# Row sums of whole score tiles added on Pool, and begins rearranged, in a feed-forward / attention / feed-forward kernel

**Profile.** How to read it: one execution, slowest core, us unless ns; L and a number is a source line. 1 busy time by engine, 2 the same in 40 slices (tenths; PEclk the granted TensorE clock), 3 DMA queues, 4 the chain that set the end, 5 groups by cost and what they waited for, 6 DMA issues and landing times.

```text
span 2700.3 us, 40685 instructions; the slowest of 8 cores (2691.1 to 2700.3 us)
## 1 busy us (share of the span) xinstructions
PE 2623.3 (97%) x12554; PEld 1169.8 (43%) x12554; DVE 1530.3 (57%) x2257; ACT 1115.3 (41%) x1824; POOL 418.7 (16%) x530
## 2 busy tenths in 40 slices
PE   6999999999999999999999999999999999999999
PEld 2444444444444344444444444444444443444444
DVE  6478459643343746844953963684434447487433
ACT  4432333356667433133233324333666763322411
POOL 3020013111112302101200300230111132030000
PEclk9999999999999999999999999999999999999999
DMA  7835545211001264863784464341100104547444
GB/s 215 241 116 174 184 124 146 32 30 19 17 2 48 79 217 135 253 205 128 226 248 154 133 199 166 115 116 29 32 1 17 48 2 148 183 147 229 167 134 143
DMA packets 75308, 337.74 MB, mean 125 GB/s; under 512 B 8160, under 2 KB 23776, under 8 KB 42336
## 3 DMA queue, kind: packets, MB, share of 16 engines
q1 hardware_dynamic: 60352, 297.07, 35.6%
q0 software_dynamic: 14208, 37.75, 6.2%
q10 hardware_dynamic: 544, 0.32, 0.0%
HBM read 334.85 MB, written 17.04 MB: 130 GB/s over the span
## 4 chain that ended last, share of the span: by engine, by line
PE 87%; DVE 5%; issue 4%; POOL 2%; ACT 1%; DMA 1%; DVEq 0%; ACTq 0%; POOLq 0%; SPq 0%
PE ps L583 31%; PE ps L603 28%; PE ps L666 8%; PE ps L713 5%; PE ps L725 4%; PE ps L662 4%; PE ps L633 3%; DVE wb L1117 1%; PE ps L738 1%; DVE tB L1043 1%; PE ps L741 1%; POOL sqt L1398 1%; DMA xn<-wall 0%; ACT pb L987 0%; DVE tB L1068 0%
## 5 line engine op out<-in xcount | busy, mean ns | idle before, releaser
L1117 DVE SCALAR_TENSOR_TENSOR wb<-ev,oddc,xn 128x512 bf16<-128x512 bf16 x976 | 717.0, 799 | 401.0 <-PE ps L583 278.0
L583 PE MATMUL ps<-xn,wb 128*128 128x512 bf16 x4096 | 890.1, 379 | 13.7 <-DVE wb L1117 8.7
L603 PE MATMUL ps<-arena,wb 128*128 128x512 bf16 x4096 | 893.3, 379 | 0.0
L583 PEld LDWEIGHTS ps<-xn,wb 128*128 128x128 bf16 x4096 | 400.4, 98 | 502.0 <-issue 24.7
L603 PEld LDWEIGHTS ps<-arena,wb 128*128 128x128 bf16 x4096 | 400.6, 98 | 483.1 <-issue 1.1
L886 ACT ACTIVATE arena<-ps,small 128x512 bf16<-128x512 f32 x512 | 350.4, 688 | 517.4 <-PE ps L583 517.2
L987 ACT ACTIVATE pb<-ps,negm 128x512 bf16<-128x512 f32 (+3 forms) x640 | 371.3, 622 | 190.2 <-PE ps L713 186.8
L896 ACT ACTIVATE pb<-ps,b2half 128x512 f32<-128x512 f32 x128 | 87.9, 687 | 530.7 <-PE ps L603 530.7
L666 PE MATMUL ps<-xn,wb 128*128 128x512 bf16 x1024 | 253.4, 382 | 0.9 <-DVE arena L1234 0.6
L1181 DVE TENSOR_TENSOR R<-R,pb 128x512 f32<-128x512 f32 x128 | 90.5, 707 | 253.1 <-ACT pb L896 253.1
L713 PE MATMUL ps<-arena 128*128 128x512 bf16 (+3 forms) x640 | 221.1, 349 | 8.6 <-ACT pb L987 4.6
(11 more groups left out here) (120 smaller groups left out, 1529.9 us busy)
## 6 DMA issues: line engine op xcount, KB each, us to landing
xn<-wall SPq DMA_DIRECT2D x256, 1024.0 KB, 6.3
wb<-wall POOLq DMA_DIRECT2D x16, 1024.0 KB, 9.0
ev<-evd SPq DMA_DIRECT2D x122, 128.0 KB, 6.6
outT<-R POOLq DMA_DIRECT2D x24, 512.0 KB, 7.1
R<-xT SPq DMA_DIRECT2D x16, 512.0 KB, 10.0
R<-xT POOLq DMA_DIRECT2D x16, 512.0 KB, 10.0
outT<-R SPq DMA_DIRECT2D x16, 256.0 KB, 6.2
evd<-sqt ACTq DMA_DIRECT2D x5, 32.0 KB, 1.6
```

Of the source, the lines that this page charges most:

```text
L583: m = pe.matmul(ps[i][:, :], wt[:, cc * 512 + i * 128: cc * 512 + (i + 1) * 128], xsl(st, cc, n0), start=(cc == 0), stop=(cc == CC - 1))
L603: m = pe.matmul(ps[b][:, :], wt[:, k * 128:(k + 1) * 128], h_act(k // 4 + 8 * (k % 4), nh), start=(k == 0), stop=(k == HC - 1))
L1117: i = dve.scalar_tensor_tensor(wb[n % 3][:, cc * 512:(cc + 1) * 512], even_place(n)[:, :], odd[:, i0 * 8 + cc: i0 * 8 + cc + 1], F[half][: ...
```

**Starting point.**

- time, median of 3: 2700.82 us (2700.41 to 2702.25)
- the profiled execution: 2701.84 us, span of its slowest core 2700.3 us
- TensorE busy: 2623.3 us (97%)
- VectorE busy: 1530.3 us (57%)
- ScalarE busy: 1115.3 us (41%)
- Pool busy: 418.7 us (16%)
- granted TensorE clock, mean of each core: 0.998 to 1.0
- chain that ended last: TensorE 87%, VectorE 5%, issue 4%, Pool 2%, ScalarE 1%, DMA 1%

**Computes.**

```python
x = x + 0.5 * ffn(layernorm(x))
x = x + attn(layernorm(x))
x = x + 0.5 * ffn(layernorm(x))        # the same weights again

def attn(x, gamma, w_qkv, w_out):      # x: (16, 2048, 1024), 8 heads of 128
    l2 = sqrt(sum(x * x, axis=-1, keepdims=True))
    q, k, v = heads(x / maximum(l2, 1e-12) * 32 * gamma @ w_qkv.T)
    sim = (q * 128**-0.5) @ k.T        # causal mask
    return softmax(sim) @ v @ w_out.T

def ffn(x, W1, b1, W2, b2, scale):     # 1024 -> 4096 -> 1024
    lt = x[:, 1:17]; even, odd = lt[:, ::2], lt[:, 1::2]
    m1 = outer(even[:, :4], odd[:, :4]); m2 = outer(even[:, 4:], odd[:, 4:])
    h = gelu(x @ W1.T + scale * x @ m1.T + b1)
    return h @ W2.T + scale * h @ m2.T + b2
```

**Patch.**

1. In units of 12 and 16 tiles (but not the last head's 16) Pool adds up the exponentials of the tiles left of the diagonal in f32 (`rowsum`); VectorE splits this sum into two bf16 halves, and TensorE adds the halves and the four diagonal tiles in one full-width accumulation. `rowsum` lies on the two `ev` buffers. The last head's 16-tile unit sums all its tiles with full-width matmuls.
2. A score tile's slot in the ring is free again when Pool has added it and its value product is done.
3. `HALVES` puts more projection halves into the units of 12 and 16 tiles and fewer into those of 4 and 8; the part-0 output projections come after all projections.
4. At the kernel's start TensorE runs matmuls on a constant (`warm`), and squares of the second block come earlier.
5. Before f2 the first slab's even row, its two halves and the normalizations are ordered anew, and the token rows and normalization sums use other banks and buffers.

```diff
-for _h in range(5, HEADS):
-    LATER += [(kind, _h, nb) for kind in "qk" for nb in range(4)]
-    LATER += [PART0.pop(0) for _ in range((4, 4, 2)[_h - 5])]
-LATER += PART0
-HALVES = [(6, 6, 6, 6)] + [(6, 4, 5, 5)] * 5 + [(6, 5, 5, 2), (3, 3, 8, 8)]
+LATER += [(kind, h, nb) for h in range(5, HEADS) for kind in "qk" for nb in range(4)] + PART0
+HALVES = [(4, 5, 8, 8)] + [(3, 3, 6, 8)] * 5 + [(3, 3, 5, 7), (2, 3, 8, 8)]
...
+def added(h, qb):
+    return qb == 2 or (qb == 3 and h < HEADS - 1)
...
             o.add(("pv", h, qb, kt, gi, ui), 0.25)
...
-            if kt % 4 == 3:
+            if added(h, qb) and kt == 4 * qb + 1:
+                o.items.append(("split", h, qb, ui))
+            if kt % 4 == 3 and (kt >= 4 * qb or not added(h, qb)):
                 o.add(("sum", h, qb, kt // 4, gi, ui), 0.25)
...
+ADD_OF = {i[4]: i[4] + (i[3] == 0) for i in SCHED if i[0] == "pv" and added(i[1], i[2]) and i[3] < 4 * i[2]}
...
# TensorE, start
+            def warm(count):
+                for _ in range(count):
+                    pe.matmul(ps[0][:, :], meanb[:, :], shi, start=True, stop=True)
...
+            warm(14)        # ahead of all; then 16, 3 and 6 in start()
...
# TensorE, row sums
+                        if added(h, qb):
+                            pe.wait_ge(g["hi"].sem, g["hi"].at((seq, ui)))
+                            pe.wait_ge(g["lo"].sem, g["lo"].at((seq, ui)))
+                            pe.matmul(ps[5][:, :], onesb[:, :], hi, start=True, stop=False)
+                            pe.matmul(ps[5][:, :], onesb[:, :], lo, start=False, stop=False)
                         for j in range(4):
...
-                            if not gathered(qb):
-                                m = pe.matmul(ps[5][:, w0:512], onesb[:, :], pb[:, p0 + w0:p0 + 512], ...
-                            else:
-                                m = pe.matmul(ps[5][32 * j:32 * j + 32, w0:512], onesb[:, 0:32], ...
+                            m = pe.matmul(ps[5][:, w0:512], onesb[:, :], pb[:, p0 + w0:p0 + 512],
+                                          start=(kt == 0), stop=(kt == 4 * qb + 3))
...
# TensorE, before f2
-                    if n == 12:
+                    if n == 10:
                         even_row(USE_NO[("w1", "f2", seq, 0, 0)])
...
# ScalarE, exponentials
                         if gi >= 8:
-                            act.wait_ge(g["rs_mm"].sem, g["rs_mm"].at((seq,) + SUM_OF[gi - 8]))
+                            if gi - 8 in ADD_OF:
+                                act.wait_ge(g["rowacc"].sem, g["rowacc"].at((seq, ADD_OF[gi - 8])))
+                                act.wait_ge(g["pv_mm"].sem, g["pv_mm"].at((seq, gi - 8)))
+                            else:
+                                act.wait_ge(g["rs_mm"].sem, g["rs_mm"].at((seq,) + SUM_OF[gi - 8]))
...
# VectorE, before f2
+                    if (qb, oc) == (1, 5):
+                        make(slab, 0)
...
                     if (qb, oc) == (3, 2):
-                        make(slab, 0)
-                make(slab, 1)
+                        make(slab, 1)
...
# Pool, behind the masks of diagonal tiles in the same list
+                    elif what == "s" and added(item[1], item[2]) and item[3] > 0:
...
+                        pool.wait_ge(g["exp"].sem, g["exp"].at((seq, gi)))
+                        if kt == 1:
+                            if held.get("rowsum"):
+                                pool.wait_ge(g["lo"].sem, g["lo"].at(held["rowsum"]))
...
+                            i = pool.tensor_add(rowsum, pb[:, p0:p0 + 512], pb[:, p1:p1 + 512])
+                        else:
+                            pool.wait_ge(g["rowacc"].sem, g["rowacc"].at((seq, gi - 1)))
+                            i = pool.tensor_add(rowsum, rowsum, pb[:, p1:p1 + 512])
+                        i.then_inc(g["rowacc"].sem, g["rowacc"].up((seq, gi)))
```

More of the change, by code:

```diff
@@ L65 @@
     "sq", "musq", "lnv", "rstd", "lt_ev", "odd", "gelu", "w2_ev", "proj_ev", "proj_evd", "nsq", "bnd_mm", "nmask", "nln", "nsqrt", "exp", "b2h",
-    "add", "var", "sub", "xnd", "res", "nmax", "nprod", "nneg", "recip", "hi", "lo", "comb", "take", "oaev", "mask", "tsub", "tok", "lq_ev", "addp", "ope", "resp", "resa", "wbt",
+    "add", "var", "sub", "xnd", "res", "nmax", "nprod", "nneg", "recip", "hi", "lo", "rowacc", "take", "oaev", "mask", "tsub", "tok", "lq_ev", "addp", "ope", "resp", "resa", "wbt",
     "cst", "warm", "mcopy", "subp", "xnp", "sqa", "shi", "slo",
@@ L174, in tail_on_pool @@
     return qb == 2 or (qb == 3 and oc % 2 == 1)
-def gathered(qb):
-    return qb >= 2
+def added(h, qb):
+    return qb == 2 or (qb == 3 and h < HEADS - 1)
 class Order:
@@ L206, in hurry @@
         self.items += [item for t, item in sorted(self.due, key=lambda d: d[0])
-                       if item[0] in ("comb", "tail") and item[3] == ui]
-        self.due = [d for d in self.due if not (d[1][0] in ("comb", "tail") and d[1][3] == ui)]
+                       if item[0] == "tail" and item[3] == ui]
+        self.due = [d for d in self.due if not (d[1][0] == "tail" and d[1][3] == ui)]
     def add(self, item, time):
@@ L269, in attn_order @@
                 put += 1
[L270 to L274, removed]
-        else:
-            o.items.append(("tail", h, qb, ui))
-            o.after(2.0, ("out", h, qb, ui))
+        o.items.append(("tail", h, qb, ui))
+        o.after(2.0, ("out", h, qb, ui))
     assert not later and not scored
@@ L286 @@
 SUM_OF = {i[4]: (i[5], i[3] // 4) for i in SCHED if i[0] == "pv"}
+ADD_OF = {i[4]: i[4] + (i[3] == 0) for i in SCHED if i[0] == "pv" and added(i[1], i[2]) and i[3] < 4 * i[2]}
+LAST_ADD = {i[5]: i[4] for i in SCHED if i[0] == "pv" and added(i[1], i[2]) and i[3] == 4 * i[2] - 1}
 LAST_G = {i[5]: i[4] for i in SCHED if i[0] == "pv"}
@@ L319, in emit @@
         pb = sb("pb", [128, 4096], BF16)
-        ev = [sb(f"ev{i}", [128, 512], BF16) for i in range(2)]
+        evs = sb("evs", [128, 1024], BF16)
+        ev = [evs[:, 512 * i:512 * (i + 1)] for i in range(2)]
+        rowsum = evs[:, :].bitcast(F32)
         tkf = sb("tkf", [128, 128], F32)
@@ L329, in emit @@
         meanf = sb("meanf", [128, 128], F32)
-        partb = sb("partb", [128, 128], BF16)
         tri = sb("tri", [128, 128], BF16)
@@ L345, in emit @@
         ps = [ctx.enter_context(nc.psum_tensor(f"ps{i}", [128, 512], F32)) for i in range(8)]
-        p7b = ps[7][:, :].bitcast(BF16)
+        token_bank = {"f1": 7, "f2": 4}
+        token_rows = {st: ps[b][0:16, :].bitcast(BF16) for st, b in token_bank.items()}
         g = {}
@@ L404, in ln_places @@
         def ln_places(st, n0):
+            if (st, n0) == ("f2", 0):
+                return rstd, tA, ps[7], 6, 7
+            if (st, n0) == ("f2", 512):
+                return tC, tC, tC, 7, 5
             if n0 % NT == 0:
-                return rstd if (st, n0) == ("f2", 0) else tB, tA, rstd, 6, 7
+                return tB, tA, rstd, 6, 7
             return tC, tC, tC, 5, 4 if (st, n0) == ("at", 1536) else 7
@@ L436, in even_place @@
         def even_place(n):
-            return ps[even_bank(n)] if even_on_pe(n) else ev[n % 2]
+            return ps[even_bank(n)][:, :] if even_on_pe(n) else ev[n % 2]
         def lt_place(st, seq):
@@ L506, in ln_square @@
                 pe.matmul(ps[b][:, :], meanb[:, :], sq_place(st, seq, n0, cc), start=(cc == 0), stop=(cc == CC - 1)).then_inc(g["sq_mm"].sem, g["sq_mm"].up((k, cc)))
-                freed[b] = ("var", k)
+                freed[b] = ("xnd", (st, seq, n0, CC - 1)) if (st, n0) == ("f2", 0) else ("var", k)
             def ln_four(st, seq, n0, half):
@@ L522, in turn_tokens @@
                 pe.wait_ge(g["tok"].sem, g["tok"].at((st, seq)))
-                bank_free(7)
+                bank_free(token_bank[st])
                 for cc in range(CC):
-                    i = pe.transpose(p7b[0:16, cc * 128:(cc + 1) * 128], tk[:, cc * 16:(cc + 1) * 16], ident[:, :])
+                    i = pe.transpose(token_rows[st][:, cc * 128:(cc + 1) * 128], tk[:, cc * 16:(cc + 1) * 16], ident[:, :])
                 i.then_inc(g["tr_mm"].sem, g["tr_mm"].up((st, seq)))
-                freed[7] = ("lq_ev", (st, seq))
+                freed[token_bank[st]] = ("lq_ev", (st, seq))
             def even_row(n):
@@ L546, in w2_side @@
                         ln_four(*k, 0)
-                    if n == n1 + 1 and t == 2:
+                    if n == n1 + 1 and t == 3:
                         ln_four(*k, 1)
                 if st == "f1" and ti == 1:
-                    for n0, half in {(11, 1): ((1024, 0),), (13, 0): ((1536, 0),), (15, 1): ((1024, 1),)}.get((n, t), ()):
+                    for n0, half in {(11, 1): ((1024, 0),), (13, 0): ((1536, 0),), (15, 2): ((1024, 1),)}.get((n, t), ()):
                         ln_four("at", seq, n0, half)
@@ L587, in ffn @@
                                     freed[i] = ("gelu", (f, ti, q, nh, i))
-                            if cold(st, seq, n0) and n == 0 and 1 <= c0 <= 3:
```

(69 more changed lines are left out.)

**Forecast.** TensorE was taken as the limit in attention. 2700.8 less 25 (row sums), 3 (kernel's begin) and 5 (second layer's begins), plus 17 of stalls, gives about 2685 us; range 2660 to 2736, faster 0.56, same 0.10, slower 0.34.

**Effect.** Slower: a run takes 2.3% more time than it did.

| | before | after |
|---|---|---|
| time, median | 2700.61 us (4 runs) | 2803.95 us (4 runs, 2759.65 to 3026.21) |
| ratio, after to before | | 1.0227, 95% interval 1.0206 to 1.0247 |
| the profiled execution, slowest core | 2701.84 us, span 2700.3 | 2759.65 us, span 2758.1 |

It is slower by 2.3%, where 2685 us was forecast.

A forecast was written before the change was run, and what follows sets the result against it.

The forecast's parts named there:

- the lead: In attention, scores running three tiles ahead hide some 3 to 4 us, leaving 1 us of stall per large unit, about 17 in all.
- the right mechanism: In attention, diagonal-tile masks queue on Pool behind its additions, so TensorE stalls, about 17 us in all.
- its paces: Within a 16-tile unit, eleven additions and a mask need 14.8 us on Pool; TensorE covers eleven tiles in 9.5 us.
- The prediction's own other side: If scores ahead hide only 2 us, large units stall about 3 us, smaller 2: 74 us, time 2742 us; slower 0.34.
- The saving of the sums: In attention, fewer row-sum matmuls on TensorE save about 12.5 us per sequence, 25 us for both.
- The begins: The second layer's begin idles 6.6 us per sequence; the earlier slab may win 2.5 us each time.
- the start: At the kernel's begin, set by VectorE (busy 13.91 of 21 us), filling TensorE's gaps gives perhaps 3 us.

**Why the prediction was wrong.**

**The main cause.** The changed kernel is slower because TensorE waits for Pool: the masks of the diagonal tiles stand in Pool's queue behind the additions, and the wait for them grew from 6.8 to 83.6 us. With VectorE making those masks and nothing else changed, the kernel took 2687.9 us instead of about 2760; with the row sums put back and the rest kept, 2674.4 us.

**The step that failed: the lead.** The prediction had the right mechanism, and its paces were right. It said that eleven additions and a mask take Pool 14.8 us (the unit looked at took 14.5, with the additions starting 1.30 us apart) and that TensorE covers those tiles in 9.5 us (8.9 measured). From the difference it took 3 to 4 us because scores run three tiles ahead, and put 1 us of stall in each 16-tile unit (these terms leave 1.3 to 2.3), little in the 12-tile ones and 17 us in all. But three tiles ahead is counted from the score matmul, and Pool may begin only when the exponential of the tile has been written: from there to TensorE's use of that tile it was 1.3 us in the 12-tile unit looked at and 1.7 us in the 16-tile one. So the first stalled 2.4 us (about 9.5 of Pool, less 1.3, less 6.0 of TensorE) and the second 4.0. Over the kernel the 16-tile units stalled 2.1 to 4.3 us, 3.4 on average, and the 12-tile units 2.2 on average, where the prediction had 1 and nothing. With the scores five tiles ahead instead of three, the wait for masks fell to 52.8 us and the kernel to 2728.3 us, which shows that the lead counts.

The prediction's own other side, a lead of 2 us with stalls of 3 and 2 us, 74 us in all, was the right case for the stall, but it had the smaller chance, and its 2742 us lay outside the stated range. The lead could have been read from the trace before: from the end of the exponential of tile 1 to the start of its value product it was 1.5 to 2.6 us in 12-tile units (2.3 on average) and 1.4 to 2.2 us in 16-tile units (1.6), never 3 to 4.

**The term that was left out: the clock.** In the scoring stretches the granted clock fell from 0.99 to 0.94 and 0.95. One stall of the changed kernel in windows (the stall, the work behind it, and what follows), and then the work behind the shorter stall of the 12-tile unit at 657.62; the clock is the third number from the end:

```profile
581.80:585.30 3.50, 0.01 (x1) 0.01 (x1) 0.00 (x0) 0.57 (x2) 3.21 (x5) 0.80 0.00 0
585.30:590.70 5.40, 5.16 (x15) 2.40 (x17) 2.44 (x7) 1.66 (x4) 1.41 (x4) 0.50 0.00 0
590.70:600.00 9.30, 9.25 (x53) 4.55 (x53) 3.92 (x7) 6.70 (x13) 2.96 (x7) 1.00 0.13 19
```
```profile
660.06:664.80 4.74, 4.36 (x24) 2.10 (x25) 2.10 (x6) 2.18 (x5) 1.23 (x4) 1.00 0.00 0
```

After 3.5 us without a matmul TensorE worked 5.4 us at 0.50 (1.2 of 2.4 GHz), and then at 1.00 again. Not every stall had this behind it: after the one of 2.44 us the clock stayed at 1.00. With matmuls on thrown-away results filled into the stalls the clock stayed at 0.99, the other work of TensorE took 24 us less, and the kernel 17 us less. The Trainium skill (TensorE: Matmul & The Clock Gate, Part 1) puts it as "activity releases the throttle"; this trace agrees: the clock fell across the stall and came back with the work.

**The saving of the sums was nearly right.** 25 us were forecast. With the masks on VectorE, where the clock is nearly that of before, TensorE is busy 21.6 us less in scoring.

**The begins and the norms were worth more, the start less.** 3 us were forecast for the start of the kernel, by TensorE's idle time in a window, and 5 us for the two begins of f2. With the row sums put back, the rest of the change gave about 27 us on the slowest core: 0.8 us at the start, 14.3 us from the end of scoring into f2, 6.0 us at the begins of attention, and 6.2 us between halves of feed-forward stages. The matmuls on a constant fill the idle time at the start and hardly shorten it. What the prediction did not price are edits of the norms in the feed-forward stages and at the begin of attention, which let TensorE come later to the matmuls on sums of squares, such as this one:

```diff
-                    if n == n1 + 1 and t == 2:
+                    if n == n1 + 1 and t == 3:
                         ln_four(*k, 1)
```

The wait there was 9.8 us in eleven places before and is gone. No run has one of these edits alone, so the split by edit is not shown.

**The sum.** Before 2700.8 us; the stall for masks +77, the lower clock about +25 (busy time 642.1 us against 617.2 for the same matmuls with the masks moved), the sums -22, all outside scoring -28: 2753 us, against 2760 measured. TensorE's idle time in scoring grew by 82.9 us (18.0 to 100.9), so about 6 us of the rest are other waits there, which I did not follow.

**Open.** Moving the masks did not make the new row sums pay: they still cost 15 us over the old ones, with 22.7 us of waits for the split sum. What the new order of the projections gives or costs by itself, and whether fewer added tiles per unit or a second buffer for the sum would pay, was not tried.

**What to carry to other kernels.**

An engine with a quarter of its time in use can still hold up another: compare the two paces within the burst, take off only the lead that remains after the producer of the data is done, and look at what short, urgent work stands behind the burst in the same queue. A stall that TensorE does not fill can cost more than its length: here the work behind one of 3.5 us ran at half clock for 5.4 us. Waits of a fraction of a microsecond that recur in many places (9.8 us in eleven here) are easy to overlook beside one window of idle time, and idle time that is filled with work for its own sake is not time won.

**What the runs showed of the hardware that was not expected.**

- The price of a stall: 83.6 us of waits for masks came with about 25 us of slower work behind them.
- Pool starts a 128x512 addition every 1.30 us, and one takes 1.17 us of it. Where both engines do the same addition into the residual (f32, 128x512), it took 1.27 us on Pool (24 of them) and 0.72 us on VectorE (128), 1.8 times. The Trainium skill (GPSIMD Engine Reference, section 3.1) gives an f32 addition of 2048 elements as 1.96 times slower on Pool; this shorter one is a little below that.
- Four 32-column matmuls side by side took 0.42 us before, only half of the 0.86 us of four wide ones, so giving them up saved less than their number suggests.
